# A new order of the steps on all five engines in the attention stage of a transformer block

### What does this kernel compute?

```python
B, L, C = 8, 1024, 512          # 8 heads of 64
xn = _layernorm(x, axis=-1)
x = x + _L0_attn_ref(xn, w_qkv, w_out, b_out) + _L0_ffn_ref(xn, w_gate, w_up, w_down)

# attention
qkv = x @ w_qkv
starts = jnp.arange(0, L - KS + 1, ST)            # KS = 4, ST = 2
idx = starts[:, None] + jnp.arange(KS)[None, :]
win = qkv[:, idx]
q, k, v = jnp.split(win, 3, axis=-1)
...
dots = jnp.einsum('bnqhd,bnkhd->bnhqk', q, k) * scale
attn = jax.nn.softmax(dots, axis=-1)
o = jnp.einsum('bnhqk,bnkhd->bnqhd', attn, v)
...
y = o @ w_out + b_out
out = out.at[:, idx.reshape(-1), :].add(y.reshape(B, N * KS, C))

# feed-forward, I = 1408
gate = fp4_linear(x, w_gate)
y = fp4_linear(x, w_up)
h = jax.nn.silu(gate) * y
return fp4_linear(h, w_down)
```

### Which lines change?

The ten strings of steps of the attention stage, two for each engine, are replaced. Each engine makes the same steps with the same instructions; the order within each engine is new, and some steps lie on the other side of the border between the two strings, and so of the loop's jump: on TensorE `s0 s1 a7 a8 p4 q8 q9 q10` of a batch (scores, attend, project_out, project_qk) now stand at the end of the second string as steps of the batch after or of the current one. No step, buffer or semaphore is changed.

```diff
--- before.py
+++ after.py
@@ -448,10 +448,11 @@
                         .then_inc(ve_zero, 16)
 
             batches(sp,
-                    "l0+ l1+ l2+ l3+ s3' r6' T3'* s4' r7' Z6' Z7' S3'* T4'* s5' r0 Z8' Z9' M0+ M1+ k0+ k1+ t0+ t1+ k2+ k3+ "
-                    "S4'* T5'* s6' r1 Z10' t2+ t3+ e4 S5'* s7' r2 e5 e6 X1'",
-                    "L0* l4+ l5+ l6+ l7+ L1* r3 e7 I0 I1 M2+ L2* Z0 Z1 M3+ M4+ k4+ k5+ k6+ k7+ M5+ M6+ M7+ M8+ "
-                    "W2+ T0* L3* e0+ e1+ t4+ t5+ S0* T1* s0 r4 Z2 Z3 L4* s1 t6+ t7+ S1* e2+ T2* s2 r5 Z4 Z5 e3+ S2* L5* X0",
+                    "l0+ e0 r5' l1+ T2'* Z6' Z7' l2+ Z8' s2' l3+ k7 L5'* S2'* r6' s3' T3'* e1 S3'* r7' s4' l4+ e2 r0 "
+                    "T4'* k0+ s5' l5+ t0+ Z9' M0+ S4'* e3 k1+ M1+ t1+ r1 l6+ k2+ t2+ k3+ T5'* t3+ Z10' s6' X1' l7+ e4 "
+                    "s7' e5 S5'*",
+                    "L0* I0 I1 M2+ Z0 Z1 M3+ e6 M4+ M5+ M6+ L1* L2* e7 M7+ L3* r2 T0* M8+ t4+ k4+ t5+ S0* t6+ r3 s0 "
+                    "t7+ W2+ T1* Z2 Z3 L4* Z4 s1 k5+ S1* k6+ Z5 r4 X0",
                     {"l": load, "k": keep, "e": edge_values, "r": residual, "s": store,
                      "L": load_unit, "S": keep_unit, "M": load_maxima, "Z": load_ready,
                      "W": first_edge, "I": first_rows, "t": turn_rows, "T": turn_unit, "X": turn_first})
@@ -550,9 +551,9 @@
 
             pool.wait_ge(half_set, 1)
             batches(pool,
-                    "o5' s0 w0 X4'* b5' V5'* o6' s1 w1 X5'* b6' r0+ W1+ o7' s2 l0+ l1+ w2 l2+ l3+ b7' s3 w3 b0",
-                    "s4 w4 b1 V0* s5 w5 X0* b2 r1+ V1* s6 W2+ l4+ l5+ w6 o0 X1* o1 l6+ l7+ V2* T0+ I0 s7 o2 o3 w7 X2* b3 V3* J0 I1 "
-                    "s8 w8 b4 X3* o4 V4* J1",
+                    "r0+ o6' b6' X4'* s2 W1+ w1 o7' b7' V5'* l0+ l1+ l2+ w2 X5'* b0",
+                    "l3+ s3 w3 s4 w4 V0* r1+ W2+ s5 X0* w5 l4+ b1 s6 T0+ I0 o0 V1* w6 o1 l5+ X1* b2 l6+ s7 l7+ V2* o2 "
+                    "J0 V3* w7 X2* o3 I1 s8 X3* b3 o4 w8 s0+ V4* b4 w0+ o5 b5 s1+ J1",
                     {"r": root, "l": low_rows, "b": add_bias, "s": shift, "w": weigh, "o": out_low,
                      "V": scale_unit, "X": value_unit, "T": all_tops, "W": all_max, "I": first_scale, "J": first_low})
 
@@ -752,11 +753,10 @@
                     dve.wait_ge(m_step, 5)
 
             batches(dve,
-                    "f3' m0 w8' O3'* u0 f4' R4'* d6' A5'* m1 w0 O4'* t0+ t1+ u1 f5' R5'* t2+ t3+ W0+ d7' "
-                    "m2 w1 O5'* n0+ n1+ u2 f6' n2+ n3+ W1+ M0+ M1+ m3 w2 g1 u3 f7'",
-                    "m4 w3 u4 A0* m5 w4 t4+ t5+ u5 R0* t6+ t7+ A1* M2+ m6 w5 O0* n4+ n5+ u6 d0 R1* d1 n6+ n7+ A2* I0 "
-                    "M3+ M4+ W2+ M5+ M6+ M7+ M8+ G0+ W3+ m7 w6 O1* d2 d3 g0+ u7 f0 R2* A3* J0 I1 "
-                    "m8 w7 f1 O2* u8 d4 f2 R3* d5 A4* J1",
+                    "f3' d5' w8' d6' O3'* t0+ t1+ f4' u0 m1 t2+ w0 t3+ R4'* f5' m2 W0+ d7' n0+ n1+ u1 O4'* n2+ A5'* "
+                    "u2 t4+ n3+ f6' w1 R5'* W1+ m3 g1 O5'* M0+ w2 t5+ u3 f7' t6+ M1+ m4 w3 t7+ u4",
+                    "M2+ A0* m5 w4 R0* m6 u5 n4+ I0 d0 n5+ d1 w5 A1* O0* n6+ M3+ M4+ W2+ M5+ u6 d2 d3 n7+ A2* M6+ R1* "
+                    "m7 w6 M7+ M8+ G0+ W3+ O1* f0 A3* g0+ J0 u7 R2* f1 d4 I1 m8 w7 f2 O2* R3* u8 J1 A4* m0+",
                     {"t": statistics, "n": normalize, "m": mask_scores, "u": sums, "w": turn_weights, "g": pack_edges,
                      "d": add_edges, "f": finish, "A": unit_scales, "R": round_unit, "O": low_unit,
                      "M": maxima, "G": unit_gains, "W": weights,
@@ -839,10 +839,10 @@
                     high(act, rows.q, rows.raw[:, k, :], rows.split, k)
 
             batches(act,
-                    "h5' o7' e0 q8 q9 q10 H4'* B5'* h6' o8' e1 q11 q12 q13 H5'* "
-                    "h7' o0 x0+ e2 x1+ q14 q15 x2+ x3+ W0+ W1+ v4 o1 e3 W2+ v5 W3+ v6 v7",
-                    "o2 e4 q0+ q1+ q2+ B0* o3 e5 q3+ q4+ H0* B1* q5+ o4 e6 x4+ x5+ h0 q6+ h1 x6+ x7+ q7+ W4+ v0+ "
-                    "H1* B2* I0 o5 e7 h2 v1+ h3 H2* v2+ B3* J0 I1 o6 e8 h4 v3+ H3* B4* J1",
+                    "H4'* x0+ q12 x1+ q13 x2+ B5'* o0 q14 q15 x3+ H5'* W0+ W1+ o1 e3 v4 W2+ v5 W3+",
+                    "v6 e4 o2 v7 o3 q0+ B0* q1+ e5 H0* q2+ o4 h0 x4+ q3+ q4+ e6 B1* x5+ q5+ q6+ h1 x6+ q7+ H1* o5 W4+ "
+                    "I0 h2 x7+ h3 e7 v0+ v1+ B2* B3* o6 J0 e8 H2* I1 v2+ h4 v3+ o7 h5 e0+ J1 H3* q8+ q9+ h6 B4* o8 "
+                    "q10+ q11+ h7 e1+ e2+",
                     {"x": high_rows, "q": qk_out, "v": v_out, "e": exponential, "o": attended, "h": out_high,
                      "B": unit_rounder, "H": high_unit, "W": weights_high,
                      "I": first_rounder, "J": first_high})
@@ -927,10 +927,9 @@
                         pe.wait_ge(ve_zero, 16)
 
             batches(pe,
-                    "s0 a7' p4' q8 q9 q10 s1 a8' p5' q11 q12 q13 s2 a0 p6' q14 q15 v4 "
-                    "s3 a1 p7' v5 v6 v7",
-                    "s4 a2 W1+ q0+ q1+ q2+ s5 a3 q3+ q4+ q5+ s6 a4 q6+ q7+ v0+ s7 a5 v1+ p0 v2+ "
-                    "s8 a6 p1 v3+ p2 p3 W2+ ",
+                    "s2 q11 p5' q12 p6' a0 q13 q14 s3 q15 p7' a1 v4 v5 s4 a2 v6",
+                    "v7 W1+ s5 q0+ a3 q1+ s6 q2+ a4 q3+ q4+ q5+ s7 q6+ a5 q7+ p0 v0+ v1+ a6 p1 s8 v2+ p2 v3+ p3 W2+ "
+                    "s0+ a7 q8+ s1+ p4 a8 q9+ q10+",
                     {"q": project_qk, "v": project_v, "s": scores, "a": attend, "p": project_out, "W": weights_ready})
 
 
```

### What does the profiler show before the change?

The page is one execution under the profiler, slowest core; times in us unless marked ns, Lnnn a source line. Parts: engine busy times, 40 slices in busy tenths (PEclk is TensorE's granted clock), DMA queues, the critical chain, the costliest instruction groups (busy, mean ns, idle before and its releaser), DMA issues.

```text
span 2425.6 us, 44720 instructions
## 1 busy us (share of the span) xinstructions
PE 2219.1 (91%) x15552; PEld 1073.9 (44%) x15552; DVE 1778.7 (73%) x3446; ACT 697.3 (29%) x1055; POOL 1291.1 (53%) x988
## 2 busy tenths in 40 slices
PE   1698888888888999589999999999999999999998
PEld 0344444444444444244444444444444444444443
DVE  5478786878686864657777777877777778777774
ACT  1233333333333332222222222222222222222221
POOL 2166555666555663535555555555555555555553
PEclk9899999999999999699999999999999999999999
DMA  6445454545455552433333333333333333333332
GB/s 222 133 105 140 118 138 118 141 120 137 121 133 123 135 117 82 154 107 76 83 88 87 78 85 88 79 84 83 88 88 80 84 88 79 82 85 87 76 80 62
DMA packets 447389, 251.81 MB, mean 104 GB/s; under 512 B 365250, under 2 KB 371922, under 8 KB 447252
## 3 DMA queue, kind: packets, MB, share of 16 engines
q1 hardware_dynamic: 445860, 244.88, 41.6%
q10 hardware_dynamic: 1104, 4.19, 0.5%
q0 software_dynamic: 288, 0.87, 0.1%
HBM read 98.91 MB, written 59.77 MB: 65 GB/s over the span
## 4 chain that ended last, share of the span: by engine, by line
PE 55%; DVE 1%; DMA 0%; POOL 0%; issue 0%; POOLq 0%; ACT 0%; SPq 0%; DVEq 0%
PE dn L1186 12%; PE gu L1171 6%; PE gu L1172 6%; PE gu L1175 6%; PE gu L1173 6%; PE gu L1176 6%; PE gu L1174 6%; PE dn L1188 6%; DMA ht<-hh 0%; POOL hv L152 0%; DVE hv L188 0%; DVE hv L186 0%; POOLq L940 0%; DVE hv L1067 0%; DVE hs L162 0%
## 5 line engine op out<-in xcount | busy, mean ns | idle before, releaser
L858 PE MATMUL acc<-late 128*128 128x512 f16 x2304 | 530.5, 388 | 98.2 <-DMA late<-xh 59.6
L1186 PE MATMUL dn<-late,ht 128*128 128x512 f16 x1408 | 430.0, 380 | 5.3 <-DMA ht<-hh 5.3
L858 PEld LDWEIGHTS acc<-late 128*128 128x128 f16 x2304 | 224.5, 99 | 387.2 <-issue 85.2
L1067 DVE SCALAR_TENSOR_TENSOR hv<-gu,row_gains,sg 128x512 f32<-128x512 f32 (+1 forms) x192 | 129.0, 672 | 281.7 <-ACT sg L1131 281.7
L152 POOL TENSOR_TENSOR hv<-hv,hs 128x1408 f32<-128x1408 f32 x64 | 165.6, 2588 | 230.1 <-DVE hv L188 230.1
L1171 PE MATMUL gu<-late,turned 128*128 128x512 f16 (+1 forms) x768 | 278.0, 362 | 5.6 <-PEq L206 5.2
L1172 PE MATMUL gu<-late,turned 128*128 128x512 f16 (+1 forms) x768 | 277.9, 362 | 0.0
L1173 PE MATMUL gu<-late,turned 128*128 128x512 f16 (+1 forms) x768 | 277.8, 362 | 0.0
L1174 PE MATMUL gu<-late,turned 128*128 128x512 f16 (+1 forms) x768 | 277.8, 362 | 0.0
L1175 PE MATMUL gu<-late,turned 128*128 128x512 f16 (+1 forms) x768 | 277.8, 362 | 0.0
L1176 PE MATMUL gu<-late,turned 128*128 128x512 f16 (+1 forms) x768 | 277.8, 362 | 0.0
(11 more groups left out here) (122 smaller groups left out, 3601.9 us busy)
## 6 DMA issues: line engine op xcount, KB each, us to landing
late<-in_L_attn_x SPq DMA_DIRECT2D x64, 256.0 KB, 3.5
normed<-late SPq DMA_DIRECT2D x64, 256.0 KB, 2.2
res<-in_L_attn_x SPq DMA_DIRECT2D x64, 256.0 KB, 2.9
attended<-res SPq DMA_DIRECT2D x64, 256.0 KB, 2.6
raw<-normed SPq DMA_DIRECT2D x64, 256.0 KB, 2.7
pr<-attended SPq DMA_DIRECT2D x64, 256.0 KB, 2.6
out<-fo SPq DMA_DIRECT2D x64, 256.0 KB, 2.1
ready<-turned SPq DMA_DIRECT2D x36, 256.0 KB
```

Of the source, the lines that this page charges most:

```text
L858: last = pe.matmul(out, lhsT, rhs, start=(at == 0), stop=(at == n - 1))
L1186: last = pe.matmul(dps[k][:, :], ht[:, k, at], w_hi, start=(at == 0), stop=(at == 2 * FC - 1))
```

### How long did it take before?

| | |
|---|---|
| time, median of 3 | 2427.28 us (2427.17 to 2428.37) |
| profiled execution: its own time | 2427.4 us |
| profiled execution: span | 2425.6 us |
| mean granted TensorE clock | 0.973 |
| PE busy | 2219.1 us (91%) |
| DVE busy | 1778.7 us (73%) |
| POOL busy | 1291.1 us (53%) |
| ACT busy | 697.3 us (29%) |

### What happened to the run time?

The edit saved 3.5% of the run time.

The kernel after takes 2342.74 us (median of 4 runs, 2341.12 to 2343.13) against 2427.23 us before: 84.5 us less, a ratio of 0.9652 with a 95% interval of 0.9635 to 0.9668. The profiled execution took 2341.0 us of span at a mean granted TensorE clock of 0.99.

A forecast was written before the change was run, and what follows sets the result against it. TensorE was taken to set the attention stage's pace, with a gap of about 17 us per batch. Saving 9.5 us per batch, seven batch periods give 66 us: 2427 - 66 = 2361 us, range 2315 to 2415.

The forecast's parts named there:

- What bounds the stage: Attention stage: TensorE sets the pace; the new order can only touch its gap of about 17 us per batch.
- The cause of the waits: Attention stage: ScalarE's copies come late behind high_unit, which waited 128.9 us for transposes; TensorE waits 6.2 us per batch.
- Alternation on TensorE: TensorE's attention order: steps alternate singly, two project_out seldom follow each other; the output tile wait was 5.7 us per batch.
- VectorE's load: Attention stage: VectorE has 94.2 us of work in a batch of 120.9 us, below TensorE's 103.7 us.
- The size per batch: Attention batch: four fifths of TensorE's waits for copies and output tile go, 0.8 x 11.9 = 9.5 us.
- Seven equal periods, head and tail the same: Whole attention stage: seven batch periods give 66 us; head and tail are taken as equal before and after.
- The jump: TensorE's loop start: the issue gap of 4.0 us per batch stays; nothing counted for the long projection now first there.
- A misread line: VectorE's loop body: mask_scores of the next batch stands last, just where TensorE wants the second scores soon after the first.
- The other side: Attention stage: tighter binding between engines costs 4 us more per batch, seven batches give 2455 us; chance of slower 0.13.

### Why was the prediction right in its direction, and where its steps missed?

The order of steps was forecast to gain 66 us, and it gained 84.5 us.

**What bounds the stage: right.** The prediction had TensorE set the pace of the attention stage, with a gap of about 17 us per batch as all that the new order can touch. Over five batches TensorE's idle time was 79.1 us, 15.8 per batch (the 17 came from one batch, with its work read in a stretch 1 us longer than the batch). It fell to 41.1 us, and the feed-forward stage stayed at 1381 us.

**The cause of the waits: half right.** The prediction had ScalarE stand behind its step for the high half of a weight unit, which waits for the transposes of the units, and so come late with the copies that TensorE waits for. In the kernel after this wait for the transposes, 25.8 us per batch before, is gone. But taken away alone, by a second buffer for the split unit, it gave 22 us of the 84.5: ScalarE then waited at its two unit steps for GpSimd. In the kernel after, too, ScalarE stands at these two steps for 105.9 us in five batches, against 168.3 us before. And taking three copies out from behind other steps, in the old order of ScalarE, cut TensorE's wait for copies from 30.9 to 10.0 us in five batches and gave nothing at all (2427.3 against 2427.5 us): waits for VectorE took 16.3 us back, and TensorE's busy time rose by 5.3 us at a lower clock. The failed step is to price a wait by itself, from the last link of its chain: in the old order most of it came back at another engine.

**Alternation on TensorE: not by itself.** The wait for the output tile was to shrink because TensorE seldom makes two output projections one after the other. With all five engines in the new order it fell from 5.7 to 2.1 us per batch; with the new order on TensorE alone it was 6.4 us.

**The main cause, as measured.** The gain is shorter waits of TensorE and the higher clock that came with them, and more than half of it appears only with the steps of the weight units in place. With all of these left out, the old order took 2339.4 us and the new 2303.5 us. The units thus cost 88 us in the old order and 39 us in the new: about 49 of the 84.5 us come from how the orders take in the unit steps, and 36 us from the order of the attention's own steps, 18.9 of these in the head and the tail. Which engine's steps do it stays open. The new order on TensorE alone took 2444.0 us and the new order on SyncE alone 2467.7 us, both slower than before; the new orders of VectorE, ScalarE and GpSimd alone were not run. Three repairs of the old order together (the second buffer, three projections moved behind the jump, the three copies earlier) gave 36.7 us.

**VectorE's load.** The prediction set 94.2 us of VectorE's work against a batch of 120.9 us and left it out of the reckoning as a limit. By windows of 15 us VectorE was busy 42.5 of 45 us in the middle of a batch, where TensorE stood idle for 8.7 us, which makes it look like the limit there. The kernel after speaks against that (window, us, busy of PE, PEld, DVE, ACT and POOL, then PEclk, DMA share, GB/s):

```profile
486.00:500.00 14.00, 12.68 (x130) 6.01 (x129) 13.72 (x28) 6.60 (x12) 10.53 (x11) 1.00 0.32 80
500.00:514.00 14.00, 14.00 (x137) 6.66 (x135) 13.69 (x25) 5.00 (x9) 11.51 (x11) 1.00 0.72 146
514.00:528.00 14.00, 12.58 (x129) 6.00 (x128) 13.72 (x23) 4.45 (x8) 9.07 (x9) 1.00 0.72 230
```

Here VectorE is busy 41.1 of 42 us, and TensorE is idle for only 2.7 us. Over five batches VectorE's busy share rose from 77% to 89% while TensorE waited less. So a full VectorE does not by itself hold TensorE up, and the gain is no relief of VectorE; what counts is whether the one step that TensorE waits for stands early enough in VectorE's order. That last is the reading that fits the run with the copies moved; no run here shows it. A run with four statistics moved to an idle stretch of VectorE took 2454.3 us, because their loads came 9 us late and a gap of 3.2 us at VectorE's jump followed, and left it open.

**The size per batch.** Forecast were 9.5 us, four fifths of the waits for copies and for the output tile. Of these 11.8 us (59.2 / 5) 8.4 went: the two waits, with 0.1 us for the v copies, are 3.4 us in the kernel after. New waits for VectorE took 1.7 us back, and the gap at the jump, for which nothing was counted, gave 1.3 us. Measured idle time: 7.6 us less. The missing term was the clock. TensorE's busy time for the same matmuls fell by 3.5 us per batch, from 528.1 to 510.7 us over five, as the granted clock went from 0.95 to 0.99. Together 11.1 us.

The Trainium skill, on the page "TensorE: Matmul & The Clock Gate", part 1, gives TensorE two levels, 1.2 and 2.4 GHz, and 426.7 and 215.7 ns from start to start of back-to-back matmuls of 512 columns. The trace of the kernel after agrees: at the start of the feed-forward stage, after 9 us of idle, they start 0.43 us apart and then 0.21 to 0.22 us.

```profile
960.80 0.63 PE L1172 MATMUL gu<-late,turned 128*128 128x512 f16 x1
961.23 0.63 PE L1173 MATMUL gu<-late,turned 128*128 128x512 f16 x1
...
963.64 0.38 PE L1174 MATMUL gu<-late,turned 128*128 128x512 f16 x1
963.86 0.38 PE L1175 MATMUL gu<-late,turned 128*128 128x512 f16 x1
```

**Seven equal periods, head and tail the same: wrong twice.** The five full periods gave 11.1 us each, the first one 14.5 us, the last, which has no unit steps and no jump, 0.8 us; together 70.6 us where 66 were forecast. The head gave 6.4 us and the tail 7.5 us, which the prediction set to zero. Most of the missing 18.5 us lies there. In the head, the stretch ahead of the first batch's edge tile, the first projections even start 6.8 us later (56.0 against 49.2 us); what makes up for it is that TensorE runs on without a wait from 102.6 us, where the old order waited 10.4 us for the transposed rows ahead of the second group's projections.

**The jump.** The gap at TensorE's loop jump, in which it waits for nothing visible, was said to stay. With all orders new it fell from 4.0 to 2.7 us per batch. With only three projections put behind the jump, on TensorE alone, it fell to 1.2 us per batch and the kernel took 8 us less: other waits took most of the idle time back, and in the profiled execution the larger part of the gain, 7.2 of 10.8 us in five batches, was busy time at a higher clock.

**A misread line.** The prediction had VectorE's masking of the next batch's scores last in its loop body. It stands at the end of the second string, which the loop makes first, and so in the middle of the body.

**The other side.** The way to a slower kernel was 4 us more per batch because the engines are bound more tightly to each other. It did not come about with all ten strings together. With one engine's strings alone the batch did get longer: from 121.4 to 124.2 us with TensorE's (17 us more in all), to 130.1 us with SyncE's (40 us more).

The Trainium skill says on the page "PSUM — Partial Sum Buffer", section "Engine vs sequencer instructions", that the queues of ScalarE, VectorE and GpSimd are strictly first in, first out. The runs agree: with SyncE's new order alone GpSimd stood up to 9.8 us for a residual load, and unit steps, copies and at last TensorE (11.7 us) behind it.

### What carries over to other kernels?

In a pipeline of engines that each run in a fixed order, a wait is not worth its length: 20.9 us of waits removed in one place changed the time by nothing here. Look at busy time by windows of a tile or two, not by batch, to see where an engine has little room; but a full window is not yet a limit, as an engine at 98% for 42 us cost the bounding engine only 2.7 us. Leave the side work out once in both orders: the difference says at once how much the two orders differ in taking it in. One engine's share of a good set of orders, taken alone, cost 17 to 40 us here, so test the set together; a move that keeps an engine's sequence and shifts only the jump was safe alone and gave 8 us.

### What did the hardware show that was not expected?

What a loop's jump cost TensorE depended here on what stood around it. With 64 short scores matmuls behind it there were 1.42 us of gap, nine matmuls, and 2.99 us more; with 36 long ones behind it 1.24 and 0.35 us. VectorE had such a gap too where it had nothing else to wait for: 3.2 us in each of five iterations with four statistics ahead of its jump, and up to 4.7 us with TensorE's new order alone.

Gaps of nearly the same length were followed by slower matmuls in one place and not in another. Between the first and the seventh batch's edge tile of the kernel before, fifteen gaps of 2.0 to 3.4 us stood ahead of twelve long matmuls; after ten of them the twelve took 4.1 to 5.3 us, after the other five 2.76 us:

```profile
561.05 2.75 PE L858 MATMUL prj<-wo,oh 128*128 128x512 f16 x12 [2.51 <-DVE res L680]
566.68 4.28 PE L858 MATMUL prj<-wo,oh 128*128 128x512 f16 x12 [2.88 <-DVE res L680]
```

In all, the change took half a microsecond off TensorE's busy time with each microsecond of idle time that it removed (3.5 against 7.6 us per batch).
